# Column halves in the prologue, turning by TensorE at the hand-over, and a last stage with features on partitions

## The diff under test

- Prologue: the key weights lie in two column halves of 288, loaded in eight parts. The first four tiles take the first half in all parts and then the second (`latent_half`); later tiles take both at once. Four row buffers in place of two; ScalarE copies two of four quarters from the fifth tile on.
- Last head: the probabilities of its tiles 2 to 7, and the last head's output, are turned by TensorE and copied by ScalarE, in place of DMA transposes. So are the first two halves of gate weights. Output products of units 0 to 5 are laid between.
- Last stage: features on partitions. A unit is 128 features by 512 rows; the weights stand in the array and 512 rows are the columns. Six banks hold output products, two hold gate products; output products run five units ahead. The bias goes into ScalarE's SiLU, and VectorE reads the output product from its bank. VectorE dequantises a half (128 features x 2048 inputs) after each unit, four ahead; one DMA transpose turns it. The last unit's output product is made last, in two halves of 256 rows. Input and output of the residual are turned on the host.
- Loads at the hand-over go through GpSimd's queue, in six output slots and five pieces of `xnT`.

```diff
@@ -63,9 +63,20 @@
...
-G_BANKS = (2, 3, 4, 7)
+P_BANKS = (5, 0, 1, 2, 3, 6)
+G_BANKS = (4, 7)
+UNITS = 64
+AHEAD = 5
...
...
-            for u in range(6, 32):
+            sp.wait_ge(wkv_ld[5], 16)
+            for u in range(8, 32):
                 sp.wait_ge(a_norm, u - 5)
                 load_half(u)
             sp.dma_start(out=cosq[:], in_=cos_q[:]).then_inc(att_ld, 16)
             sp.dma_start(out=sinq[:], in_=sin_q[:]).then_inc(att_ld, 16)
             sp.dma_start(out=mask[:], in_=mask_d[:]).then_inc(att_ld, 16)
-            sp.wait_ge(a_cp, 48)
-            sp.wait_ge(a_cp3, 16)
+            sp.wait_ge(a_cp, 36)
+            sp.wait_ge(a_cp3, 28)
             sp.dma_start(out=xn_scr.rearrange("(k p) n -> p k n", p=128),
                          in_=xnT_own[:].rearrange("p (k n) -> p k n", k=32)).then_inc(xs_st, 16)
...
-                             in_=wkv_t[:, 8 * k:8 * k + 8, :]).then_inc(wkv_ld[k], 16)
+                gp.memset(kr_pad[k][:], 0.0).then_inc(pad_set, 1)
+            gp.wait_ge(xa_ld[2], 16)
+            for k in range(8):
+                gp.dma_start(out=wkv_bf[:, 2304 * k:2304 * k + 2304].rearrange("p (k m) -> p k m", k=8),
+                             in_=wkv_t[k // 4, :, 8 * (k % 4):8 * (k % 4) + 8, :]).then_inc(wkv_ld[k], 16)
             for m in range(12):
                 if m < 4:
...
@@ -562,22 +663,35 @@
                                       xnb[t % 2][:, K * 128:K * 128 + 128], ident[:])
                 tr.then_inc(a_xtr, 1)
...
+            def latent_half(t, hf, q):
                 xt = xnT_of(t)
-                if q == 0 and t >= 2:
+                if hf == 0:
+                    wait_copied(4 * t + q)
+                elif q == 0:
+                    pe.wait_ge(a_row, t + 1)
+                if t == 0:
+                    pe.wait_ge(wkv_ld[4 * hf + q], 16)
+                for K in range(8 * q, 8 * q + 8):
+                    mm = pe.matmul(latent_banks(t)[hf][:, 0:288], xt[:, K, :], key_weights(hf, K),
+                                   start=(K == 0), stop=(K == 31))
+                if q == 3:
+                    mm.then_inc(a_kv if hf else a_half, 1)
...
+                pe.transpose(ps_tr[:, 640:768], kr_pad[t % 4][:, 0:128], ident[:]).then_inc(a_tr, 1)
             pe.wait_ge(const_ld, 32)
-            for t in range(17):
+            for t in range(2):
                 for q in range(4):
-                    if t < 16:
+                    turn_rows(t, q)
+            for k in range(4):
+                latent_half(0, 0, k)
+                latent_half(1, 0, k)
+                if k == 1:
+                    for q in range(4):
+                        turn_rows(2, q)
+                    latent_half(2, 0, 0)
+                if k >= 1:
+                    latent_half(2, 0, k)
+            for q in range(4):
+                turn_rows(3, q)
+                if q >= 1:
+                    latent_half(3, 0, q - 1)
+            latent_half(3, 0, 3)
+            for k in range(4):
+                for t in range(4):
+                    latent_half(t, 1, k)
+            for q in range(4):
+                turn_rows(4, q)
+            transpose_latent(0)
+            for t in range(5, 17):
+                for w in range(8):
+                    latent(t - 1, w)
+                    if w == 3:
+                        transpose_latent(1 if t == 5 else t - 3)
+                    if w == 5 and t == 5:
+                        transpose_latent(2)
+                if t < 16:
+                    for q in range(4):
                         turn_rows(t, q)
-                    if q == 1 and t >= 3:
-                        transpose_latent(t - 3)
-                    if t == 2:
-                        latent(0, q)
-                    if t >= 2:
-                        latent(t - 1, q)
             for m in range(12):
                 if m < 2:
                     transpose_latent(14 + m)
...
@@ -749,17 +888,57 @@
                                    start=(j == 0), stop=(j == 2 * i + 1))
                 mm.then_inc(pv_mm, 1)
...
+            def turn_probabilities(n):
+                p, j0, j1 = TURNS[n]
+                i = ORDER[p]
+                pe.wait_ge(s_exp, 8 * (H - 1) + p + 1)
+                if n >= 1:
+                    pe.wait_ge(pt_cp, n)
+                for j in range(j0, j1):
+                    tr = pe.transpose(turn_ps[:, (j - j0) * 128:(j - j0) * 128 + 128],
+                                      P[i][:, j * 128:j * 128 + 128], ident[:])
+                tr.then_inc(pt_mm, 1)
...
+            def project(u, K0, K1):
+                f, hf = divmod(u, 2)
+                if K1 == 32:
+                    pe.wait_ge(ot_cp, hf + 1)
+                else:
+                    pe.wait_ge(o_ld[hf], 16 * K1)
+                for K in range(K0, K1):
+                    if K == K0 or K == 16:
+                        pe.wait_ge(wo_ld[output_slot(f, K // 16)], 16)
+                    mm = pe.matmul(bank(P_BANKS[u]), wo_r[output_slot(f, K // 16)][:, (K % 16) * 128:(K % 16) * 128 + 128],
+                                   oT[:, K * NT + hf * 512:K * NT + hf * 512 + 512],
+                                   start=(K == 0), stop=(K == 31))
+                    if K == 15 and hf == 1:
+                        mm.then_inc(wo_used, 1)
+                if K1 == 32:
+                    mm.then_inc(sp_mm, 1)
             pe.wait_ge(a_trcp, 16)
...
-                        pe.wait_ge(o_ld[0], 16 * 24)
-                        pe.wait_ge(o_ld[1], 16 * 24)
-                        pe.wait_ge(wo_ld[0], 16)
-                        project_outputs(0, range(0, 4))
-                    if not more and p == 4:
-                        pe.wait_ge(wo_ld[1], 16)
-                        project_outputs(1, range(0, 2))
-                    if not more and p == 5:
-                        project_outputs(1, range(2, 4))
-            pe.wait_ge(s_exp, NSLOT - 1)
-            project_outputs(0, range(4, 8))
+                        project(0, 0, 14)
+            turn_probabilities(6)
+            project(1, 0, 8)
+            turn_probabilities(7)
             values(NSLOT - 4)
-            project_outputs(1, range(4, 8))
-            for s in range(NSLOT - 3, NSLOT):
-                values(s)
-            pe.wait_ge(wo_ld[2], 16)
-            project_outputs(2, range(0, 8))
+            project(1, 8, 16)
+            turn_probabilities(8)
+            project(1, 16, 24)
+            values(NSLOT - 3)
+            values(NSLOT - 2)
+            turn_outputs(0)
+            project(1, 24, 31)
+            values(NSLOT - 1)
+            project(2, 0, 16)
+            turn_outputs(1)
+            project(2, 16, 31)
+            turn_first_weights(0)
+            project(0, 31, 32)
+            project(1, 31, 32)
+            project(2, 31, 32)
+            project(3, 0, 16)
+            turn_first_weights(1)
+            project(3, 16, 32)
+            turn_first_weights(2)
+            project(4, 0, 16)
+            turn_first_weights(3)
+            project(4, 16, 32)
+            pe.wait_ge(wt_cp, 4)
+            project(5, 0, 32)
...
@@ -1026,213 +1234,248 @@
                 sp.dma_start_transpose(out=oT[:, c:c + 512].rearrange("p (q n) -> p q n", q=4),
                                        in_=o_row[n % 2][:]).then_inc(o_ld[n % 2], 16)
...
-            def turn_weights(b):
-                sp.wait_ge(w_deq, b + 1)
-                if 1 <= b < 62:
-                    load_integers(b + 2)
-                if b >= 4 and b % 4 < 3:
-                    sp.wait_ge(wg_used, 3 * (b // 4 - 1) + b % 4 + 1)
...
+            def turn_weights(j):
+                f, a = divmod(j, 2)
+                sp.wait_ge(w_deq, j + 1)
+                if f == 1:
+                    sp.wait_ge(sp_mm, 6)
+                if f >= 2 and a == 0:
+                    sp.wait_ge(wg_used, f - 1)
+                if f >= 2 and a == 1:
+                    sp.wait_ge(gp_mm, 2 * f - 2)
+                sp.dma_start_transpose(out=wg_r[j % 4][:].rearrange("p (k n) -> p k n", k=16),
+                                       in_=w_nat[j % 2][:]).then_inc(wT_ld[j % 4], 16)
+            sp.wait_ge(a_rope, 32)
...
-                if b == 3:
-                    gp.wait_ge(s_exp, NSLOT)
-                if b >= 6 and b % 4 < 3:
-                    gp.wait_ge(wo_used, 3 * (b // 4 - 1) + b % 4 + 1)
-                elif b >= 6:
-                    gp.wait_ge(sp_mm, b - 3)
-                gp.dma_start(out=output_weights(b)[:].rearrange("p (k n) -> p k n", k=4),
-                             in_=wout_t[b // 4, b % 4].rearrange("k p a n -> p k (a n)")).then_inc(wo_ld[b % 4], 16)
+            load_outputs(0, 0)
+            load_outputs(0, 1)
+            gp.wait_ge(pj_mm, own_groups_done(31))
+            gp.wait_ge(pt_ld[ORDER[0]], 16 * H)
+            gp.wait_ge(pt_ld[ORDER[1]], 16 * H)
+            load_first_integers(0)
+            load_outputs(1, 0)
+            load_outputs(1, 1)
```

(232 more changed lines are left out.)

466 lines of the change are left out of this document (224 added, 242 removed).

## What the kernel has to compute

```python
xn = layernorm(x)                                   # x: 4 x 2048 x 4096, float32
# s: attention with latent keys, 32 heads
c_q = xn @ w_q_down                                 # 4096 -> 1536
c_kv, k_rope = xn @ w_kv_down, rope(xn @ w_k_rope)  # 4096 -> 512 and 64
scores = (q_nope . w_uk . c_kv + rope(q_rope) . k_rope) / sqrt(192)   # causal
out_h = softmax(scores) @ c_kv @ w_uv[h]
s = concat(out_h) @ w_out                           # 4096 -> 4096
# g: gate with 4-bit weights, groups of 128 along the input
w = qweight * scales + scaled_zeros                 # 4096 x (32 groups x 128)
g = silu(xn @ w.T + bias)
return x + s * g
```

## Baseline

| | before |
|---|---|
| time, median of 3 | 2217.56 us |
| the profiled execution, its time / span of its slowest core | 2215.94 / 2214.4 us |
| TensorE busy / weight loads / VectorE / ScalarE | 94% / 72% / 49% / 31% |
| TensorE in 0 to 60 us / 60 to 90 us | 7.8 / 24.9 us busy |
| DMA share and rate, 30 to 60 us | 1.00, 213 GB/s |
| TensorE in 1300 to 1340 us, granted clock | 1.73 us busy, 0.54 and 0.50 |
| DMA share and rate, 1450 to 1800 us | 1.03, 195 GB/s |
| bytes moved | 358.06 MB |

### Profiler output for the unedited kernel

The page is one execution under the profiler, slowest core; times in us unless marked ns, Lnnn a source line. Parts: engine busy times, 40 slices in busy tenths (PEclk is TensorE's granted clock), DMA queues, the critical chain, the costliest instruction groups (busy, mean ns, idle before and its releaser), DMA issues.

```text
span 2214.4 us, 48873 instructions; the slowest of 8 cores (2202.7 to 2214.4 us)
## 1 busy us (share of the span) xinstructions
PE 2090.4 (94%) x19040; PEld 1595.5 (72%) x19040; DVE 1095.1 (49%) x2288; ACT 687.4 (31%) x1099; POOL 82.4 (4%) x134
## 2 busy tenths in 40 slices
PE   1899999999999999999999838999999999999998
PEld 1688444666666666666666637888888888888887
DVE  3685000466666666666666522444444444444444
ACT  2464100455555555555555400000000000000001
POOL 0000000000000000000000000000000000000000
PEclk9999999999999999999999978999999999999999
DMA  9766743499999998989887998899999999999983
GB/s 203 237 227 163 169 76 57 80 135 136 137 137 133 138 136 135 138 136 139 133 128 128 145 249 205 171 194 194 194 194 180 188 203 206 191 191 195 196 180 91
DMA packets 620833, 358.06 MB, mean 162 GB/s; under 512 B 497088, under 2 KB 567104, under 8 KB 614464
## 3 DMA queue, kind: packets, MB, share of 16 engines
q1 hardware_dynamic: 536992, 232.37, 55.6%
q0 software_dynamic: 43008, 78.13, 23.8%
q10 hardware_dynamic: 40608, 44.44, 6.3%
HBM read 286.17 MB, written 25.17 MB: 141 GB/s over the span
## 4 chain that ended last, share of the span: by engine, by line
PE 92%; DMA 4%; ACTq 2%; issue 1%; DVE 1%; ACT 0%; SPq 0%; DVEq 0%; POOLq 0%
PE ps_all L1129 20%; PE ps_all L1109 19%; PE ps_all L616 7%; PE ps_all L670 7%; PE ps_all L732 6%; PE ps_all L746 5%; PE ps_all L733 5%; PE ps_all L690 5%; PE ps_all L679 5%; PE ps_all L702 4%; PE ps_ka L575 3%; PE ps_kb L577 3%; DMA xa<-x_ln 2%; ACTq L949 1%; PE ps_x L561 1%; DMA wkv_bf<-wkv_t 1%
## 5 line engine op out<-in xcount | busy, mean ns | idle before, releaser
L1109 PE MATMUL ps_all<-wo_r,oT 128*128 128x256 bf16 x3904 | 438.1, 273 | 43.9 <-ACT s_keep L1181 41.2
L1129 PE MATMUL ps_all<-wg_r,xnT 128*128 128x256 bf16 x4096 | 456.8, 273 | 0.0
L1109 PEld LDWEIGHTS ps_all<-wo_r,oT 128*128 128x128 bf16 x3904 | 383.2, 98 | 89.3 <-issue 44.4
L1129 PEld LDWEIGHTS ps_all<-wg_r,xnT 128*128 128x128 bf16 x4096 | 400.4, 98 | 46.7
L876 DVE TENSOR_REDUCE negm<-ps_all 128x1 f32<-128x2048 f32 (+7 forms) x256 | 347.7, 1358 | 80.4 <-PE ps_all L733 63.4
L944 ACT ACTIVATE P<-ps_all,negm 128x2048 bf16<-128x2048 f32 (+7 forms) x256 | 312.9, 1224 | 238.7 <-DVE negm L876 238.7
L1208 DVE TENSOR_SCALAR w_nat<-q_st,scz 128x128 bf16<-128x128 int32 x1024 | 267.5, 346 | 237.2 <-DMA wg_r<-w_nat 216.5
L1185 ACT ACTIVATE gb_t<-gb_t 128x512 f32<-128x512 f32 x64 | 40.3, 630 | 728.8 <-DVE gb_t L1219 695.3
L732 PE MATMUL ps_all<-kn,qn 128*128 128x512 bf16 (+1 forms) x640 | 229.1, 358 | 6.8 <-ACT P L944 2.5
L733 PE MATMUL ps_all<-krT,qr 128*128 128x512 bf16 (+1 forms) x640 | 223.9, 358 | 0.0
L873 DVE TENSOR_TENSOR ps_all<-ps_all,mask_sb 128x256 f32<-128x256 f32 x256 | 110.2, 431 | 179.4 <-PE ps_all L733 176.4
(11 more groups left out here) (67 smaller groups left out, 1503.4 us busy)
## 6 DMA issues: line engine op xcount, KB each, us to landing
q_st<-q_t SPq DMA_DIRECT2D x62, 1024.0 KB, 7.6
xa<-x_ln SPq DMA_DIRECT2D x32, 1024.0 KB, 7.7
wo_r<-wout_t POOLq DMA_DIRECT2D x62, 512.0 KB, 7.7
wh<-wh_t POOLq DMA_DIRECT2D x32, 640.0 KB, 8.6
x_t<-x_ln ACTq DMA_DIRECT2D x64, 256.0 KB, 6.0
out_own<-x_t ACTq DMA_DIRECT2D x64, 256.0 KB, 5.4
wqd_bf<-wqd_t POOLq DMA_DIRECT2D x12, 1024.0 KB, 10.3
xn_scr<-xnT_own SPq DMA_DIRECT2D x1, 8192.0 KB, 35.6
```

The lines of the kernel that those rows point to most:

```text
L1109: mm = pe.matmul(bank(P_BANKS[rt // 2])[:, (rt % 2) * 256:(rt % 2) * 256 + 256], oT[:, K * NT + rt * 128:K * NT + rt * 128 + 128], output_ ...
L1129: mm = pe.matmul(bank(G_BANKS[rt // 2])[:, (rt % 2) * 256:(rt % 2) * 256 + 256], xnT[:, K * NT + rt * 128:K * NT + rt * 128 + 128], wg_r[b ...
```

## Forecast, written ahead of the run

TensorE, busy 94% of the span, was taken as the bound, so time could come only from its idle stretches or cheaper matmuls. Terms -12 -35 -8 -4 = -59 us gave about 2160 us, range 2138 to 2193.

## Measured

Faster: a run takes 3.0% less time than it did.

The changed kernel took 2152.87 us (median of 10 runs) against 2217.14 us before on the same chips: ratio 0.9695, 95% interval 0.9681 to 0.9709, 3.05% faster. The median is over all ten runs, the ratio over the undisturbed ones alone. The predicted 2160 us lay 7 us above it. By the medians the gain is 64 us, by the ratio 68.

The account below looks back on a forecast made before the run.

Parts of the forecast that it names:

- Prologue: Start of kernel: key weights by column halves, all in after some 85 us against 103; some lost on VectorE and ScalarE; -12 us.
- Hand-over: Between attention and last stage: TensorE's waits of 41.2 and 2.7 us filled with six output units and transposes; net -35 us.
- 5.5 us for 98 transposes: Hand-over: cost of 98 added transposes on TensorE, as eight take 0.45 us; 5.5 us.
- 5 us for a late load: Hand-over: allowance of 5 us for a late load, as 14 MB must be in before the first gate product.
- Matmuls with 512 columns: Last stage: one 512-column product takes 216.3 ns, 256-column ones 109.2 ns each; over 4096 pairs -8 us.
- The end: Kernel's end: chain leaves TensorE 11 us before the end; only half a unit now left behind the last matmul; -4 us.
- The case against: Last stage, queues full: 64 units each waiting 1.5 us return 96 us, about 2255 us; given little, slower 0.06.

## Afterwards

### Why the prediction came out near, and which steps were off

It said 59 us faster, 2160 us; measured were 64 us, 2152.87 (68 us by the ratio). The parts below are those of the two profiled executions, 64.0 us apart. **The main cause of the gain is the hand-over from attention to the last stage:** from the last score to the first gate product the slowest core needed 42.6 us in place of 85.9, 43 of the 64 us. Two parts of the change were tested: moving the issues alone is not enough, and without TensorE's turns 29 us are lost again. Before, ScalarE issued the loads itself, 47 us in a row, while TensorE waited 41.2 us for it to copy a bank; with nothing but the issuing engine changed in the kernel before, that wait vanished, but 24.2 us came back as waits for output and gate weights and the kernel got only 15 us faster. The change also starts the loads earlier (integers and more of the output weights from 1236 us on, rows 10 us ahead of the last score in place of 21 us behind it), and TensorE's turning of the last head makes that possible: with DMA transposes put back and the early loads kept, a transpose landed in 14.4 us in place of 4.7, TensorE waited 38.7 us, and the kernel was 29 us slower than the changed one. What TensorE's turning is worth with the loads at their old places, no run shows.

- **Prologue, forecast -12 us: right in mechanism, too small.** TensorE begins the first half of the key weights at 30.9 us in place of about 66. The first query product comes 17.9 us earlier. The estimate's own figures, all in after 85 us in place of 103, give 18; it had taken 6 off for a loss in the new order on VectorE and ScalarE, and that deduction is what was mis-sized. Some loss is there: TensorE's waits in the first 200 us fell by 24.4 us (57.2 to 32.8), 6.5 more than the query product gained; of the waits left, 3.6 us are for one copy of ScalarE; and the granted clock was 0.94 from 30 to 60 us and 0.96 from 90 to 120, where it had been 1.00. With the old prologue put back the kernel was 12.0 us slower, its median core some 16.
- **Hand-over, forecast -35 us net, with 5.5 us for 98 transposes and 5 us for a late load.** Its terms do not add up to that: waits of 41.2 and 2.7 us, less 5.5 and 5, make 33.4. The wait was named rightly, as standing behind transfers issued one after another. The size came out near: -43.3 us to the first gate product, and later 10.5 us for waits for weights and rows on the slowest core, and some for the clock. Two statements in the step were wrong. The transposes on TensorE were priced as a cost of 5.5 us and nothing else, while they are what the early loads rest on, 29 us. And the rows were said to be needed later than before; the output products ahead of the first gate product are six units of 6.91 us, 41.5 us in all, where they were six blocks of 6.99 us, 41.9. That the rows start under attention does not matter: with all of them issued only after its last values the kernel was 2.4 us slower, within the uncertainty. They then still started right behind these values and not 14 us later, as when only the issuing engine was changed; what those 14 us are worth was not measured by itself.
- **Matmuls with 512 columns, forecast -8 us: mis-sized.** 216.3 ns had been got from a group's busy time over its count; start to start it is 215.8, so over 4096 pairs it is 10.6 us, and with 256 columns put back in the changed kernel it was 10.4 us slower. The Trainium skill (TensorE: Matmul & The Clock Gate, "Wait — 56ns, not 53.3ns?") gives columns divided by 2.4 GHz plus about 2.5 ns for matmuls that follow each other; an estimate from that is 109.2 and 215.8 ns, and the trace agrees with both.
- **The end, forecast -4 us: right in size, from a wrong start.** The forecast counted 11 us from where the chain of waits leaves TensorE, but TensorE worked on for 3.5 us after that point. Its last matmul ended 7.5 us before the span's end in the old profile (2206.9 of 2214.4) and 3.3 us in the new (2147.1 of 2150.4).
- **The case against, that 64 units would each wait 1.5 us for turned weights, did not come.** From 1400 us on TensorE waits for nothing that the trace shows. Turned weights are late by up to 2.5 us a core, at the hand-over, while the queues are fullest.
- **What the sum had as a lump of 5 us for a late load is real, and in the profile it falls on one core.** Eight cores load at once; in the profiled execution one core waited 9.0 us for output weights that GpSimd had held back until a piece of rows landed, and ended 9.6 us behind the median core. It is not always that core nor that much: over seven executions the slowest core was one of five and ended 3.6 to 11.1 us behind the median. Without the hold no core waits for them; the gain of 3.6 us is not clear of the noise.

Against the forecast the prologue gave 5.9 us more, attention 1.4 and the way to the first gate product 8.3, and all behind it 10.6 us less: matmuls and end brought 14.8 us there, and the slowest core's late loads (10.5 us) and some 3 us that are not split further took 13.4 of them back. So the closeness of the sum is in part luck: errors of both signs cancelled.

### What to carry to other kernels

Where an engine stands still between stages, look at the issues of its releaser before its data: an engine that issues large loads through its own sequencer cannot copy a bank in the meantime. Then ask what the freed time meets, as moving the issue alone brought a third of the wait. Here DMA transposes on the critical path and bulk loads did not go together, and a few microseconds of turning on TensorE (98 transposes, some 5.5 us by the pace of eight in 0.45) bought the early loads.

### What the runs showed of the hardware

- Four loads of 2 MB held ScalarE's sequencer for 29.3 us and GpSimd for 3.55 us, with the same sources and destinations, in the same order.
- DMA transposes of probabilities landed in 4.7 us (median) beside 1.5 to 3 MB of loads and in 14.4 us beside 6 MB.
- A matmul of 256 columns follows the next after 109.2 ns and one of 512 after 215.8, each with its own weight load; at 256 columns it is 109.2 whichever operand was loaded into the array.
- With the same program, one core of eight can wait 9 us for a load at the hand-over for which the others do not wait at all; the time of the kernel is that core's.
